# Four graph layers on one core: adjacency products first in layers 2 and 3, and transposes by VectorE blocks and DRAM in place of TensorE

## The chip, the core and the metric

The program runs on one core of a Trainium2 chip. A core has a matrix engine (TensorE, PE in the profile, with its weight loads as PEld), VectorE (DVE), ScalarE (ACT), GpSimd (POOL) and SyncE (SP), which here only issues DMAs. The metric is the device time of one execution in microseconds (us), as the median of three runs.

## The reference, cut to what matters

There are 32 graphs of 256 nodes with 256 features (`x`) and a 256x256 adjacency (`adj`) each. Four layers follow each other, and each ends in a residual and a layer norm:

```
x = layernorm(x + L0(x, adj))   # hypergraph convolution 256->512, relu, layer norm, convolution 512->256, + x
x = layernorm(x + L1(x, adj))   # three times adj @ (x @ W) + b, with relu after the first two
x = layernorm(x + L2(x, adj))   # relu(x @ Wa + (adj @ x) / deg @ Wb),  deg = row sums of adj
x = layernorm(x + L3(x, adj))   # y = x @ w; s = y @ a; A = exp(leaky(8 tanh((s_i + s_j)/8))) * adj
                                # A = A / rowsum(A) * rowsum(adj);  A @ x @ w
```

## The kernel before, in words

Each graph is 128 partitions by T=2 row tiles by 256 columns. LANES=4 graphs are in flight ("lanes", each with its own buffers and its own 2 PSUM banks), and eight rounds of four make up the 32 graphs. Every matrix product is done in 32-bit on operands split in two parts, a high one rounded to the matrix engine's format and a low one (the rest), as three products: high by high, high by low, low by high. So behind most products stand an ACT step that copies the high part out of PSUM (names with "h" at the end) and a DVE or POOL step that subtracts to get the low part (names with "l").

The work of one graph is a list of named steps for each engine (`STEPS_PE`, `STEPS_SC` for ACT, `STEPS_DV`, `STEPS_GP`), and a string of digits for each engine (`TURNS_PE` and so on) says whose lane's next step is played next; a "w" plays a set-up step from the `ONCE_` lists. `TURNS_SP` is the same for the loads and stores. The orders are written out by hand and fixed: an engine that waits for one lane holds up all that stand behind it in its string. Each step waits for the counters of the steps that it reads.

The steps that the change touches:

- `hT0`, `hT1` (`h_transpose`, L418): eight 128x128 transposes on TensorE turn the hidden layer `h` of layer 0 for the product with `W2` (`Pa`, `Pm`, `Pb`). `hTh0/1` (ACT, L615) and `hTl0/1` (DVE, L808) copy both parts out of PSUM into `big`.
- `x2T` and `x3T` (`cur_transpose`, L463): four transposes each turn the normalised rows between layers 1 and 2, and 2 and 3. `x2Th`, `x3Th` are ACT copies (L591), `x2Tl`, `x3Tl` DVE subtractions (L758).
- Layer 2: `S` = x2 @ Wb, evacuated by `Sh` (L621) and `Sl` (L840); `P1` = x2 @ Wa, copied by `P1c`; `agga`, `agg` = adj @ S.
- Layer 3: `Ya`, `Y` = x3 @ [w, v] with the score column v = w a; `Yh` (L625), `Yl` (L872), `s8` (L868); `s_row` spreads the scores over a row by two transposes; tanh, `leaky`, exp, `A`; then `R` = A @ Y.
- Small DVE steps on 128x2 columns: `nb` (L801, `shift`, four times a graph), `q` (L890), `s8`.
- The `root` steps (`rsh`, `rs1` to `rs4`, POOL, L1014) take the inverse square root for each layer norm.

Of the kernel before, what the change touches and what calls it, by code (L numbers as in the profile page):

```python
# [24 lines left out]
STEPS_PE = """Ka, K, Z, U1a, U0, U1, hT0, hT1, Pa, Pm, Pb, ya, y, Z1a, Z1, X1a, X1, S2a, S2, X2a, X2, S3a, S3, o3a, o3,
    x2T, Sa, S, P1, agga, agg, x3T, Ya, Y, s_row, Ra, R"""
ONCE_PE = """sums"""
TURNS_PE = """001102w000 1001321101 0102302012 2110202101 0320302010 1301012030 1212310130 0010012121 3230210301
# [12 lines left out]
    2033213103 02233"""  # L41
STEPS_SC = """aTh, BHh, xh, BHl, Kh, Zh, hTh0, h, hTh1, Vh, x1, x1h, Z1h, X1f, X1h, S2h, X2f, X2h, S3h, x2, x2Th, Sh, P1c,
    x3, x3Th, Yh, tanh, exp, Ah, out"""
ONCE_SC = """W1h, C1h, WTh, C2h, C3h, wh"""
TURNS_SC = """w001200101 12w0123323 3100wwww02 1110230012 0220031010 0101121030 1313020212 0102123010 1020221210
# [1010 lines left out]
```

## Time and profile before

| what | us |
|---|---|
| median of three runs (lowest to highest) | 931.18 (930.52 to 931.79) |
| the profiled execution, its own time | 931.4 |
| its span, from the first to the last instruction | 929.6 |

In the profile a line of a group says: line, engine, operation, out<-in, shapes, how many; then the busy time in us of all of them together, the mean ns of one, and the idle time of the engine in front of them. TensorE's instructions overlap, so a mean of theirs is longer than the step from one start to the next.

### The profile page before, as it was taken

What the parts mean: (1) busy time and instruction counts of PE and PEld (TensorE: products, weight loads), DVE (VectorE), ACT (ScalarE), POOL (GpSimd) and SP (SyncE); (2) the same over time, 40 slices, a digit from 0 to 9 for tenths busy, and PEclk for the clock granted to TensorE, in tenths of its full rate; (3) what the DMA queues carried; (4) which work ended last, traced back from release to release, by engine and by line L of the source; (5) the groups of instructions that cost most, each with busy time, mean ns of one, the idle gap of its engine ahead of it and who ended that gap; (6) DMA issues with size and microseconds to landing.
All of it is one profiled execution on the core that took longest, in us unless ns stands there. A gap on an engine that the chain in (4) does not pass through costs nothing.

```text
span 929.6 us, 18641 instructions
## 1 busy us (share of the span) xinstructions
PE 901.2 (97%) x7012; PEld 868.3 (93%) x7012; DVE 713.3 (77%) x2065; ACT 653.3 (70%) x1255; POOL 497.1 (53%) x596
## 2 busy tenths in 40 slices
PE   7999899999999999999999999999999999999994
PEld 7999899999999999999999999999999998889994
DVE  6856777787787787787787777787777776976486
ACT  6556677777777776777777677776777776774665
POOL 6644455545555545565545565644555553466513
PEclk9999999999999999999999999999999999999998
DMA  8000101110001110001111000111100110110001
GB/s 243 2 1 3 45 24 36 35 36 24 24 23 35 36 35 24 24 25 34 36 35 31 26 26 25 35 36 28 31 23 24 35 36 1 57 47 1 1 2 46
DMA packets 30058, 29.91 MB, mean 32 GB/s; under 512 B 2320, under 2 KB 29584, under 8 KB 29968
## 3 DMA queue, kind: packets, MB, share of 16 engines
q1 hardware_dynamic: 29968, 28.72, 10.2%
q8 instruction: 56, 0.92, 0.4%
q14 instruction: 34, 0.28, 0.1%
HBM read 20.32 MB, written 8.39 MB: 31 GB/s over the span
## 4 chain that ended last, share of the span: by engine, by line
PE 85%; ACT 6%; POOL 4%; DVE 3%; issue 1%; DMA 0%; POOLq 0%; ACTq 0%; SPq 0%; DVEq 0%
PE ps L320 78%; POOL op_low L943 3%; PE ps L418 3%; PE ps L463 3%; ACT hid L601 2%; ACT op_high L560 2%; PE ps L504 1%; DMA adj<-in_adjT_dram 0%; POOL big_low L943 0%; DVE stats L784 0%; DVE op_low L758 0%; ACT cur L539 0%; POOL small L1014 0%; DVE tmp L829 0%; ACT big_high L578 0%
## 5 line engine op out<-in xcount | busy, mean ns | idle before, releaser
L1014 POOL TENSOR_TENSOR small<-small,minus_half 128x2 f32<-128x2 f32 x160 | 111.8, 699 | 196.9 <-DVE small L793 196.7
L758 DVE TENSOR_TENSOR op_low<-ps,op_high 128x512 fp32r<-128x512 f32 x192 | 130.5, 682 | 81.4 <-ACT op_high L591 81.0
L591 ACT ACTIVATE op_high<-ps 128x512 fp32r<-128x512 f32 x192 | 113.7, 593 | 108.3 <-PE ps L320 91.0
L943 POOL TENSOR_TENSOR op_low<-hid,op_high 128x512 fp32r<-128x512 f32 x96 | 123.8, 1292 | 69.2 <-ACT op_high L560 69.1
L539 ACT ACTIVATE cur<-tmp,small 128x256 f32<-128x256 f32 x192 | 104.5, 593 | 29.1 <-DVE small L801 26.8
L943 POOL TENSOR_TENSOR rows_low<-cur,rows_high 128x512 fp32r<-128x512 f32 x64 | 76.6, 1198 | 81.4 <-ACT rows_high L554 77.1
L784 DVE BATCH_NORM_STATS2 stats<-tmp 128x6 f32<-128x256 f32 x256 | 95.9, 417 | 2.9
L601 ACT ACTIVATE hid<-ps,c_t 128x256 f32<-128x256 f32 x128 | 53.0, 466 | 44.6 <-PE ps L320 44.6
L560 ACT ACTIVATE op_high<-hid 128x512 fp32r<-128x512 f32 x96 | 60.4, 633 | 5.8 <-DVE hid L820 3.9
L943 POOL TENSOR_TENSOR aT_low<-adj,aT_high 128x512 fp32r<-128x512 f32 x32 | 41.3, 1291 | 40.2 <-ACT aT_high L546 40.2
L943 POOL TENSOR_TENSOR big_low<-hid,big_high 128x512 fp32r<-128x512 f32 x32 | 41.5, 1297 | 36.2 <-ACT big_high L569 36.2
L320 PE MATMUL ps<-WT_high,op_high 128*128 128x256 f32 x256 | 51.5, 283 | 0.7 <-ACT op_high L591 0.7
L320 PE MATMUL ps<-C_high,op_high 128*128 128x256 f32 x256 | 51.7, 284 | 0.3 <-ACT op_high L560 0.3
L320 PE MATMUL ps<-W2T_high,big_high 128*128 128x256 f32 x256 | 51.6, 283 | 0.0
L320 PE MATMUL ps<-WT_low,op_high 128*128 128x256 f32 x256 | 51.3, 281 | 0.0
L320 PE MATMUL ps<-W2T_low,big_high 128*128 128x256 f32 x256 | 51.2, 281 | 0.0
L320 PE MATMUL ps<-C_low,op_high 128*128 128x256 f32 x256 | 51.1, 281 | 0.0
L770 DVE SCALAR_TENSOR_TENSOR hid<-ps,small,b_t 128x512 f32<-128x512 f32 x64 | 45.4, 746 | 4.6 <-PE ps L320 4.5
L615 ACT ACTIVATE big_high<-ps 128x512 fp32r<-128x512 f32 x64 | 38.0, 593 | 15.5 <-PE ps L418 15.5
L320 PE MATMUL ps<-WT_high,op_low 128*128 128x256 f32 x256 | 46.1, 282 | 0.2 <-DVE op_low L758 0.2
L320 PE MATMUL ps<-C_high,op_low 128*128 128x256 f32 x256 | 43.4, 291 | 2.6
L320 PE MATMUL ps<-W2T_high,big_low 128*128 128x256 f32 x256 | 45.8, 280 | 0.0
(167 smaller groups left out, 2938.6 us busy)
## 6 DMA issues: line engine op xcount, KB each, us to landing
adj<-in_adjT_dram SPq DMA_DIRECT2D x32, 256.0 KB, 2.7
cur<-in_x_dram SPq DMA_DIRECT2D x32, 256.0 KB, 2.7
out_dram<-hid SPq DMA_DIRECT2D x32, 256.0 KB, 2.1
tmp<-in_C_dram SPq DMA_DIRECT2D x3, 256.0 KB, 8.4
raw_W<-in_W1T_dram SPq DMA_DIRECT2D x1, 512.0 KB, 3.7
raw_W<-in_W2T_dram SPq DMA_DIRECT2D x1, 512.0 KB, 7.1
raw_WT<-in_WT_dram SPq DMA_DIRECT2D x1, 512.0 KB, 7.6
b_t<-in_b_dram SPq DMA_DIRECT2D x1, 256.0 KB, 6.2
```

The source lines that it names most:

```text
L320: last = nc.tensor.matmul(d, left[i][:, k, m * P:(m + 1) * P], right[j][:, k, 0:cols], start=opens and (i, j) == passes[0] and k == ks[0], ...
L418: last = nc.tensor.transpose(bank[q][b][:, f % T, t * P:(t + 1) * P], h512[q][:, t, f * P:(f + 1) * P], ident[:, :])
L539: last = nc.scalar.activation(dst[q][:, t, :], tmp[q][:, t, :], ACT.Identity, bias=col(q, NB)[:, t:t + 1], scale=col(q, RS)[:, t:t + 1])
L560: nc.scalar.activation(op[q][0][:, :, :], hid[q][:, 0:T, :], ACT.Copy).then_inc(sc_done[q], 1)
L591: nc.scalar.activation(op[q][0][:, :, :], bank[q][0], ACT.Copy).then_inc(sc_done[q], 1)
L601: last = nc.scalar.activation(hid[q][:, f, :], bank[q][1][:, f, :], ACT.Relu, bias=bias[:, f:f + 1])
L615: nc.scalar.activation(big[q][0][:, T * b:T * b + T, :], bank[q][b], ACT.Relu).then_inc(sc_done[q], 1)
L758: nc.vector.tensor_tensor(op[q][1][:, :, :], bank[q][0], f32(op[q][0][:, :, :]), ALU.subtract).then_inc(dv_done[q], 1)
L770: nc.vector.scalar_tensor_tensor(h512[q][:, t, :], ps[q][:, t, :], col(q, DN)[:, t:t + 1], b1_t[:, :], ALU.mult, ALU.add).then_inc(dv_done ...
L784: last = nc.vector.bn_stats(st(q, which)[:, t, 0:6], tmp[q][:, t, :])
L943: return nc.gpsimd.tensor_tensor(dst, whole, f32(high), ALU.subtract)
L1014: nc.gpsimd.tensor_tensor(col(q, RS), mv(q)[:, :, 1], minus_half[:, :], ALU.pow)\
```

## The change

Layer 0: `h` is no longer turned on TensorE. DVE transposes it in 32x32 blocks inside the partitions (`hB0`, `hB1`, one for each row tile), SP stores the result in a DRAM scratch and loads it back with the blocks in crossed places, and ACT (`hTh`) and POOL (`hTl`, before on DVE) split it. The relu is done once for each tile (`h0`, `h1`) ahead of that. The `P` products are ordered by row tile, tile 1 first.

Layer 2: the product with the adjacency comes first. `GT` = (adj @ x2) transposed takes the rows of x2 as they stand (`x2h` on ACT, `x2l` on POOL), `GTh` and `GTl` evacuate it, and `agg` = GT @ Wb follows. `P1` still needs x2 transposed: DVE turns the rows `t2` from before the layer norm in blocks (`x2B`), they go through DRAM as `h` does, the scale of the norm is applied in `P1c`, and its mean is taken out by centring `Wa` once (`cWT`). The degree comes from the column of ones in `o3`.

Layer 3: `R` = (A @ x3) transposed, evacuated by `Rh`, `Rl`, then `O` = R @ w. The scores come from two DVE multiply-and-sum instructions on the rows before the norm (`sv`) against a centred row v; `s8` scales them.

The small steps `nb`, `s8`, `q` become two instructions on 128x1 columns with a scalar read through a pointer, in place of one on 128x2 with two tensors. `x1`, `root`, layer 1 and the first half of layer 0 stay. All orders are new.

```diff
+STEPS_PE = """Ka, K, Z, U1a, U1, U0, Pa, Pm, Pb, ya, y, Z1a, Z1, X1a, X1, S2a, S2, X2a, X2, S3a, S3, o3a, o3, GTa, GT,
+    agga, P1, agg, s_row, Ra, R, Oa, O"""
+STEPS_SC = """aTh, BHh, BHl, xh, Kh, Zh, h1, h0, hTh1, hTh0, Vh, x1, x1h, Z1h, X1f, X1h, S2h, X2f, X2h, S3h, x2, x2h,
+    x2Th, GTh, P1c, x3, tanh, x3h, exp, Ah, Rh, out"""
+STEPS_DV = """HT, Be, dmax, drec, Dn, Kl, Zl, Upre1, Upre0, hB1, hB0, bnh, aggrh, V, t1, bn1, aggr1, nb1, Z1l, S2l, S3l,
+    degc, t2, bn2, x2B, aggr2, nb2, rdeg, GTl, u, t3, bn3, aggr3, sv, nb3, s8, leaky, A, Rl, rrec, q, t4, bn4,
     aggr4, nb4"""
+STEPS_GP = """Bel, aTl, w_col, xl, xb, rsh, hTl1, hTl0, Vl, rs1, x1l, x1b, X1l, X2l, rs2, x2l, x2Tl, rs3, x3l, Al, rs4"""
+TURNS_SP = """w a0 x0 w a1 w w x1 w w w w w w w w w w H0 w h0 a2 G0 x2 g0 w a3 x3 H1 h1 G1 g1 H2 h2 G2 g2 t0 b0 H3 h3 G3
+    g3 a0 t1 b1 x0 o0 t2 b2 a1 H0 h0 G0 g0 x1 o1 t3 a2 b3 H1 h1 G1 g1 x2 o2 t0 a3 b0 H2 h2 G2 g2 x3 o3 t1 a0 b1
...
+            def blocks_away(q, it):
+                sp.wait_ge(*after("x2B", q, it))
+                sp.dma_start(scratch[q][:, :], turned[q]).then_inc(blocks_out[q], 16)
+            def blocks_home(q, it):
+                sp.wait_ge(blocks_out[q], it.count(16, 16))
+                sp.dma_start(crossed[q].rearrange("p (a e) -> p a e", a=S),
+                             scratch[q].rearrange("(a b) (s e) -> (b s) a e", b=B, s=S)).then_inc(blocks_back[q], 16)
...
+                    sp.dma_start(h_scratch[q][t][:, :], h_turned[q][:, t * FH:(t + 1) * FH]).then_inc(h_out[q][t], 16)
...
+                    sp.wait_ge(*after("bnh", q, it))
+                    sp.wait_ge(h_out[q][t], it.count(16, 16))
...
+            def wt_sums():
...
+                for k in range(T):
+                    last = nc.tensor.matmul(ps[3][:, 0, 0:F], ones[:, :], raw_WT[:, k, :], start=(k == 0),
...
-            def h_transpose(b):
...
-                            last = nc.tensor.transpose(bank[q][b][:, f % T, t * P:(t + 1) * P],
...
-            def cur_transpose(q):
...
+                **in_two(tiles0, rows.__getitem__, aT.__getitem__, N, ("x2h",), LEFT_HIGH, LEFT_LOW, "x2l", "GT"),
+                **in_two(tiles1, op.__getitem__, of([v[:, T:2 * T, :] for v in WTp]), F, ("GTh",), LEFT_HIGH,
+                         LEFT_LOW, "GTl", "agg", ("WT",)),
...
+                for t in range(T):
+                    last = nc.scalar.activation(hid[q][:, t, :], bank[q][0][:, t, :], ACT.Identity,
+                                                scale=col(q, RS)[:, t:t + 1])
...
-                    nc.vector.scalar_tensor_tensor(col(q, NB), mv(q)[:, :, 0], -1.0, col(q, RS), ALU.mult, ALU.mult)\
...
+                    for t in range(T):
+                        last = nc.vector.tensor_scalar(col(q, NB)[:, t:t + 1], mv(q)[:, t, 0:1], col(q, RS)[:, t:t + 1],
+                                                       -1.0, ALU.mult, ALU.mult)
...
+                    nc.vector.transpose(h_turned[q][:, t * FH:(t + 1) * FH].rearrange("p (s c b) -> p s c b", s=S, b=B),
+                                        h512[q][:, t, :].rearrange("p (c b s) -> p s c b", s=S, b=B))\
...
+            def raw_scores(q, it):
...
+                for t in range(T):
+                    last = nc.vector.scalar_tensor_tensor(hid[q][:, t, :], tmp[q][:, t, :], 0.125, v_row[:, :],
+                                                          ALU.mult, ALU.mult, accum_out=col(q, SRAW)[:, t:t + 1])
...
+            def hidden_low(t):
+                def step(q, it):
+                    pool.wait_ge(*after(f"hTh{t}", q, it))
+                    less(h_parts[q][t][1], h_home[q][t], h_parts[q][t][0]).then_inc(gp_done[q], 1)
```

## Rows read from the trace of the kernel before

**Rows 1.** The page's busy times: us, share of the span, instructions of each engine.

```profile
PE 901.2 (97%) x7012; PEld 868.3 (93%) x7012; DVE 713.3 (77%) x2065; ACT 653.3 (70%) x1255; POOL 497.1 (53%) x596
```

**Rows 2.** Windows: length, then busy us of each engine (instructions), clock, DMA share.

```profile
0.00:10.00 10.00, 5.60 (x24) 5.33 (x25) 4.59 (x16) 6.45 (x12) 5.99 (x52) 1.00 0.86 248
...
200.00:300.00 100.00, 99.55 (x797) 96.80 (x796) 79.52 (x236) 73.65 (x143) 56.83 (x64) 1.00 0.10 30
...
300.00:400.00 100.00, 99.52 (x784) 96.14 (x784) 79.78 (x235) 73.05 (x141) 52.07 (x58) 1.00 0.10 30
```

**Rows 3.** The chain that ended last, in order of time: start us, us, what.

```profile
121.54 8.38 PE ps L320 x68
...
406.58 0.44 PE ps L463 x4
...
419.18 0.87 PE ps L418 x8
...
730.10 8.37 PE ps L320 x68
```

**Rows 4.** Groups of instructions on TensorE: transposes and the set-up sums.

```profile
L463 PE MATMUL ps<-ident,cur 128*128 128x128 f32 x256 | 39.0, 275 | 0.7 <-ACT cur L539 0.7
L418 PE MATMUL ps<-ident,hid 128*128 128x128 f32 x256 | 34.9, 273 | 0.2 <-DVE hid L770 0.2
...
L347 PE MATMUL ps<-gW,ones 128*128 128x256 f32 x8 | 1.9, 379 | 0.0
```

**Rows 5.** Groups on VectorE: count, busy us, mean ns of one.

```profile
L758 DVE TENSOR_TENSOR op_low<-ps,op_high 128x512 fp32r<-128x512 f32 x192 | 130.5, 682 | 81.4 <-ACT op_high L591 81.0
...
L808 DVE SCALAR_TENSOR_TENSOR big_low<-ps,big_high 128x512 fp32r<-128x512 f32 x64 | 42.4, 662 | 0.1
...
L725 DVE TENSOR_SCALAR_CACHE_REDUCE op_high<-adj 128x256 fp32r<-128x256 f32 x64 | 23.9, 409 | 5.3 <-DMA adj<-in_adjT_dram 5.3
...
L801 DVE SCALAR_TENSOR_TENSOR small<-small 128x2 f32<-128x2 f32 x128 | 22.4, 175 | 27.2 <-POOL small L1014 27.1
...
L840 DVE TENSOR_TENSOR rows_low<-ps,rows_high 128x512 fp32r<-128x512 f32 x32 | 22.0, 686 | 10.0 <-ACT rows_high L621 10.0
...
L725 DVE DVE_READ_ACCUMULATOR op_high<-adj 128x1 f32 x64 | 5.0, 78 | 0.0
```

**Rows 6.** Groups on ScalarE.

```profile
L591 ACT ACTIVATE op_high<-ps 128x512 fp32r<-128x512 f32 x192 | 113.7, 593 | 108.3 <-PE ps L320 91.0 <-PE ps L463 17.2
...
L610 ACT ACTIVATE hid<-hid 128x1024 f32<-128x1024 f32 x32 | 34.0, 1062 | 2.3 <-PE ps L418 2.2
...
L578 ACT ACTIVATE big_high<-op_high,inv_count_high 128x256 fp32r<-128x256 f32 x64 | 28.8, 499 | 1.7 <-DVE inv_count_high L734 1.6
...
L554 ACT ACTIVATE rows_high<-cur 128x512 fp32r<-128x512 f32 x32 | 20.0, 626 | 0.1
```

**Rows 7.** Groups on GpSimd.

```profile
L943 POOL TENSOR_TENSOR op_low<-hid,op_high 128x512 fp32r<-128x512 f32 x96 | 123.8, 1292 | 69.2 <-ACT op_high L560 69.1
...
L943 POOL TENSOR_TENSOR rows_low<-cur,rows_high 128x512 fp32r<-128x512 f32 x64 | 76.6, 1198 | 81.4 <-ACT rows_high L554 77.1 <-ACT rows_high L550 4.2
```

**Rows 8.** DMA: the queue (packets, MB, share), and issues with KB and us to landing.

```profile
q1 hardware_dynamic: 29968, 28.72, 10.2%
...
adj<-in_adjT_dram SPq DMA_DIRECT2D x32, 256.0 KB, 2.7
...
out_dram<-hid SPq DMA_DIRECT2D x32, 256.0 KB, 2.1
...
raw_W<-in_W2T_dram SPq DMA_DIRECT2D x1, 512.0 KB, 7.1
```

**Rows 9.** Timeline of VectorE and GpSimd around 824 us: start us, us, engine, instruction.

```profile
824.00 0.16 DVE L886 RECIPROCAL small<-ps 128x2 f32<-128x2 f32 x1
824.20 0.77 DVE L890 TENSOR_TENSOR small<-small 128x2 f32<-128x2 f32 x1
...
823.65 1.29 POOL L1000 TENSOR_TENSOR tmp<-cur,b_t 128x512 f32<-128x512 f32 x1
```

More of the change, by code:

```diff
@@ L27 @@
-ONCE_PE = """sums"""
-TURNS_PE = """001102w000 1001321101 0102302012 2110202101 0320302010 1301012030 1212310130 0010012121 3230210301
[12 rows of a table removed]
[L41 to L45, printed above, removed]
[9 rows of a table removed]
-    0212332121 3233012023 2133131122 0032123103 3021201312 3102023023 313023"""
@@ L56 @@
-STEPS_DV = """HT, Be, dmax, drec, Dn, Kl, Zl, Upre0, Upre1, bnh, hTl0, aggrh, hTl1, V, t1, bn1, aggr1, nb1, Z1l, S2l, S3l,
-    t2, bn2, aggr2, nb2, x2Tl, Sl, degc, rdeg, u, t3, bn3, aggr3, nb3, x3Tl, s8, Yl, leaky, A, rrec, q, t4, bn4,
-    aggr4, nb4"""
-ONCE_DV = """W1l, g2, centre, W2h, W2l, b2half, bb, va, vs, vh, vl"""
-TURNS_DV = """00w1122000 0w0111133w w00www1001 0102222011 112000w023 23331ww022 w112123101 3023000021 2022303330
[15 rows of a table removed]
-    0220333233 3"""
-STEPS_GP = """aTl, Bel, w_col, xl, rsh, xb, Vl, rs1, x1l, X1l, X2l, x1b, rs2, rs3, Al, rs4"""
@@ new lines, in o3_start, with o3_end, p1_product @@
+            def o3_start(q, it):
+                pe.wait_ge(*after("S3h", q, it))
+                product(banks(q)[1:], aT[q], rows[q], T, F + 2, passes=RIGHT_HIGH, stop=False)\
+                    .then_inc(pe_done[q], 1)
+            def o3_end(q, it):
+                pe.wait_ge(*after("S3l", q, it))
+                product(banks(q)[1:], aT[q], rows[q], T, F + 2, passes=RIGHT_LOW, start=False)
+                product(banks(q)[:1], aT[q], rows[q], T, F + 2).then_inc(pe_done[q], 1)
+            def p1_product(q, it):
+                weights_split(it, "WT")
+                pe.wait_ge(*after("x2Tl", q, it))
+                pe.wait_ge(*after("GTl", q, it))
+                left = [[v[:, t, :, :] for v in x2_T[q]] for t in range(T)]
+                for t in range(T):
+                    for i, j in ((0, 0), (0, 1), (1, 0)):
+                        for k in range(T):
+                            last = nc.tensor.matmul(bank[q][0][:, t, :], left[t][i][:, k, :], WTp[j][:, k, :],
+                                                    start=t == 0 and (i, j, k) == (0, 0, 0),
+                                                    stop=t == T - 1 and (i, j, k) == (1, 0, T - 1))
+                last.then_inc(pe_done[q], 1)
@@ new lines, in mixed @@
+            def mixed(q, passes, start=True, stop=True):
+                for m in range(T):
+                    for i, j in passes:
+                        for k in range(T):
+                            last = nc.tensor.matmul(
+                                bank[q][0][:, m, :], x3_left[m][q][i][:, k, :], AP_[q][j][:, k, :],
+                                start=start and m == 0 and (i, j) == passes[0] and k == 0,
+                                stop=stop and m == T - 1 and (i, j) == passes[-1] and k == T - 1)
+                return last
@@ L889, in r_scale @@
                 own(q, "rrec", it)
[L890 removed]
+                for t in range(T):
+                    last = nc.vector.tensor_scalar(col(q, QQ)[:, t:t + 1], col(q, RREC)[:, t:t + 1],
+                                                   col(q, DEG)[:, t:t + 1], None, ALU.mult)
+                last.then_inc(dv_done[q], 1)
             def t4(q, it):
@@ L1023, in _ @@
                 "aTl": adj_low, "Bel": count_low, "w_col": w_column, "xl": rows_low("xh"), "xb": x_and_bias,
-                "rsh": root("aggrh"), "Vl": hid_low("Vh"), "rs1": root("aggr1"), "x1l": rows_low("x1h"),
+                "rsh": root("aggrh"), "Vl": hid_low("Vh"), "rs1": root("aggr1"), "x1l": rows_low("x1h"), "x2l": rows_low("x2h"), "x3l": rows_low("x3h"),
+                "x2Tl": x2_turned_low, "hTl0": hidden_low(0), "hTl1": hidden_low(1),
                 "x1b": x1_and_bias, "X1l": hid_low("X1h"), "X2l": hid_low("X2h"), "rs2": root("aggr2"),
```

370 lines of the change are left out of this document (238 added, 132 removed), and 81 rows, old and new, of tables (TURNS_DV, TURNS_GP, TURNS_PE, TURNS_SC).

## The prediction

> **What bounds the kernel now.** I read the page's busy times first, to see which engine is full; then the windows, since a share of the whole span mixes ramps and steady state; then the chain of waits, the groups, the DMA issues and, for one point, the timeline.
>
> TensorE is busy 97% of the span, DVE 77%, ACT 70%, POOL 53% [rows 1]. In the middle TensorE works 99.5 of 100 us and the others 80, 73 and 52 to 57 [rows 2]: TensorE is the bound, and the rest of the kernel hangs on it only in the ramps. The chain shows the period: the same stretch of 68 products starts at 121.54 and, 22 graphs later, at 730.10 [rows 3], so one graph takes (730.10 - 121.54)/22 = 27.66 us; 32 of them are 885 us, and some 44 us are ramps. In one period the other engines work (mean of the two steady windows [rows 2]): DVE 22.03, ACT 20.29, POOL 15.06 us.
>
> **TensorE's part.** Per graph the kernel before issues 200 products and 18 transposes. After it I count 200 products (P 24, y 12, Z1 to S3 60, o3 12, GT 12, agg 12, P1 12, R 12, O 12, K 8, Z 12, U 12) and two transposes (`s_row`). The order of multiplication changes nothing in their number: what goes is 16 transposes. On the chain four take 0.44 us and eight 0.87 us [rows 3], so 2 x 0.44 + 0.87 = 1.75 us a graph and 56.0 us in 32. The groups' busy times, whose ends overlap with the products behind them, give 39.0 + 34.9 = 73.9 us [rows 4]; that is the upper end, and I take the chain's, because it counts from start to start. New in the set-up are two sums over ones (four took 1.9 us [rows 4]: 0.95) and two transposes (0.22): 1.2 us.
>
> **What the other engines get.** The gain stands only if none of them needs more than 27.66 - 1.75 = 25.9 us a graph.
>
> DVE loses `hTl0/1` (2 x 0.662), `x2Tl`, `x3Tl` (2 x 0.682), `Sl` and `Yl` (2 x 0.686): 4.06 us. It gains `GTl`, `Rl` (1.36); a second instruction in six small steps, priced at the 78 ns of the shortest one that follows another (0.47; the other end is a full 175 ns each, 1.05); `sv`, two multiply-and-sum passes over 256 columns like L725's, with their accumulator reads, 2 x (0.409 + 0.078) = 0.97 [rows 5]. That makes 22.03 - 4.06 + 1.36 + 0.47 + 0.97 = 20.77 us. Then come three block transposes of 512 columns, which no row shows. The lower end is one pass over 512 columns, 0.66 to 0.69 us [rows 5]; the upper one is two passes, 1.36, if a block has to be filled before it is emptied. I take 0.68, as one instruction with one input: 22.8 us. By the upper end it is 24.9. The Trainium skill (VectorE: DVE Perf Modes, The three transpose paths) gives 311 ns for a 128x128 transpose of 2-byte elements; four of these, as an estimate, are 1.24 us and would make DVE 24.5 us.
>
> There is a second load on DVE. At 824.20 the small step `q`, with two inputs in SBUF, took 0.77 us instead of its usual sixth of a microsecond, and ended with the POOL instruction that had begun at 823.65 and lasted 1.29; the reciprocal in front of it, under the same POOL instruction but with its input in PSUM, took 0.16 [rows 9]. So a DVE instruction with two SBUF inputs can be held until POOL is done. The change takes that form away from the small steps (one tensor and a pointer) and brings it in `sv`, twice; `leaky` has it already. POOL's share grows: 15.06 + three lows of 1.29 (`hTl0/1`, `x2Tl`) + two of 1.20 (`x2l`, `x3l`) [rows 7] = 21.3 us, 83% of a period. Three held instructions, each meeting POOL 83% of the time with half of 1.29 left, cost 3 x 0.83 x 0.65 = 1.6 us: DVE 24.4 us. The bounds are 0 and 3 x 1.29. The Trainium skill (SBUF — State Buffer, Who interferes with whom) states the same as a rule: two SBUF inputs on DVE against a POOL instruction that reads SBUF, and the second to start waits for all of the first. By that rule alone, with the low end of the transposes, DVE comes to 24.4 us and stays under 25.9; without it, to 22.8.
>
> ACT: eight copies out of PSUM become six (-1.19), the two `hTh` come from SBUF (0.626 for 0.593, +0.07), `x2Th` +0.63, `x2h` and `x3h` +1.25, two relus for one (2 x 0.626 - 1.062 = +0.19), `P1c` in two scaled halves (2 x 0.499 - 0.593 = +0.41) [rows 6]: 20.29 + 1.35 = 21.6 us. POOL 21.3, as above. So DVE, ACT and POOL come to 88 to 95%, 84% and 83% of a period that TensorE still sets. I cost their new work at nothing; if the cover fails, the excess over 25.9 us counts 32 times.
>
> **The trips through DRAM.** Per graph three stores of 256 KB and three loads; a store of that size landed in 2.1 us, a load in 2.7 [rows 8]: 4.8 us a trip, 12 at the outer end if the load takes the 7.1 us of a crowded set-up load and the store nearly as long. The queue's load is small: 28.7 MB take 10.2% of the DMA engines [rows 8], and 192 x 0.262 = 50 MB more make about 28%, or twice the added part if its 512-byte pieces cost as much as the 1 KB ones now. The trip of `h` stands in the graph's own chain: block transpose, store, load, `hTh`, `hTl`, `Pm`, `Pb`. The trip of x2 starts at `t2` and runs beside bn2, aggr2, rs2, nb2, x2, x2h, x2l, GT, GTh, so it ends about when `GTl` does. What hides them is the other three lanes. A graph has 4 x 25.9 = 103.6 us between its starts; all its work set end to end, with nothing overlapped, is 25.9 + 24.4 + 21.6 + 21.3 us and two trips of 4.8, 102.8 us, and much of that overlaps (high and low halves, statistics beside products). So the lanes are long enough. What is not elastic is the order. SP's queue now interleaves `H h G g t b` with the loads `a x` and stores `o`; SP waits at each, so behind a late `b0` stand the next lane's `H`, and behind that its x and a. On ACT, POOL and TensorE the steps `hTh`, `hTl` and `Pa` hold up the three other lanes' steps behind them.
>
> **The ramps.** In the first 10 us TensorE works 5.6 [rows 2]. The first graph's trip stands nearly bare there, until the second lane has products to give: I take 4 us (bounds 0 and two trips, 9.6). At the end four graphs run together as before; layer 3 loses x3's transposes and Y ahead of the scores and gets R's evacuation and O behind them, which about balance: 0.
>
> **In steady state** the order is fuller than before. I allow 0.2 us a graph that TensorE waits more than now: 6.4 us (bounds 0 and 1 us, 32).
>
> **The sum**, against the profiled execution's span of 929.6: 929.6 - 56.0 + 1.2 + 4 + 6.4 = 885.2. Around the span lay 931.4 - 929.6 = 1.8 us: 887.0. That execution was 0.2 us above the median of the runs shown (931.18), so the forecast is 887 us.
>
> **The rivals.**
> *Late trips (slower).* The fixed orders assume some time for a trip; each microsecond by which `hTh` or `x2Th` gets its data later, and which no other lane's step ahead of it covers, is lost on TensorE once a graph, 32 us in all. It decides at (931.2 - 887)/32 = 1.4 us a graph. For it: set-up loads took 7.1 us in company, SP issues in order, and the pieces are smaller and land across partitions. Against it: 10% of DMA use now, 28% or a little more then. With 2 us a graph the time is 887 + 64 = 951.
> *DVE becomes the bound.* With two passes for a transpose it needs 20.77 + 4.09 + 1.6 = 26.5 us, 0.6 over TensorE's: 887 + 19 = 906. It makes the kernel slower only above (27.66 - 20.77 - 1.6)/3 = 1.76 us for one transpose. For it: the strided reading, and POOL at 83%. Against it: nothing near 1.8 us for 512 columns stands in the rows.
> *More than the chain shows.* If the transposes cost their busy time, 73.9 us, and the ramps nothing, it is 931.2 - 73.9 + 1.2 + 6.4 = 865.
> *It doesn't do what it says* only in part: two transposes in 18 stay.
>
> **The numbers.** Forecast as summed, within 868 to 905: 0.70. DVE bound: 0.09, of which 0.01 slower. Late trips: 0.15, of which 0.10 slower, 0.03 within 0.2% (what a measurement here can just tell from no change) and 0.02 still faster. Below 868: 0.06. So faster 0.70 + 0.06 + 0.08 + 0.02 = 0.86, same 0.03, slower 0.11. The range 866 to 922 takes in the DVE-bound case and leaves out the late trips beyond 1.1 us a graph (about 0.13) and a little below (0.05).
>
> **What would show it.** The period between equal stretches of TensorE near 26.0 us; its steady windows at 99% or close; the transpose group at 0.65 to 0.75 us with 96 instructions; DVE at 88 to 95% and `sv` with some instructions near a microsecond; landings of the scratch loads near 3 us. Wrong: TensorE waiting for `hTh` or `x2Th` behind a DMA in each period; a DVE with no idle time; TensorE's busy time down by clearly more or less than 55 us.

## The result and the profile after

The changed kernel takes 918.98 us (median of four runs, 914.85 to 920.7) against 931.39 (930.52 to 931.79) for the kernel before: a ratio of 0.9861, 95% interval 0.9827 to 0.9896. It is faster by 12.4 us, where 44 were forecast; the time lies in the range, near its upper end. The profiled execution took 920.7 us, its span is 918.8. It is the longest of the four, whose spans run from 912.9 to 918.8 us; a few microseconds in what follows lie within that spread.

The page of the kernel after, busy times, TensorE's clock in 40 slices, and the chain by engine; below them two groups of issues:

```profile
PE 863.1 (94%) x6506; PEld 816.6 (89%) x6506; DVE 775.8 (84%) x2359; ACT 688.5 (75%) x1351; POOL 706.8 (77%) x758
...
PEclk8999999999999999999999999999999999999988
...
PE 47%; DVE 26%; DMA 12%; ACT 9%; issue 4%; POOL 2%; SPq 0%; POOLq 0%; DVEq 0%; ACTq 0%
...
hid<-h_blocks SPq DMA_DIRECT2D x64, 256.0 KB, 3.1
...
hid<-blocks SPq DMA_DIRECT2D x32, 256.0 KB, 2.8
```

TensorE runs 506 instructions fewer (16 x 32, less the six of the set-up), but its share fell from 97% [rows 1] to 94%: it no longer works nearly all the time. The loads from the scratch land in about 3 us, as forecast.

Windows of the kernel after: length, busy us of TensorE, weight load, DVE, ACT, POOL, then clock, DMA share, GB/s.

```profile
200.00:300.00 100.00, 97.55 (x764) 93.23 (x763) 87.64 (x272) 79.97 (x159) 81.09 (x83) 1.00 0.29 91
300.00:400.00 100.00, 97.41 (x750) 92.36 (x749) 89.02 (x275) 78.88 (x155) 81.19 (x82) 1.00 0.29 96
```

DVE at 88 to 89%, ACT at 79 to 80% and POOL at 81% are close to the forecast (88 to 95, 84, 83). Yet TensorE waits 2.5 us in 100 where it waited half a microsecond [rows 2].

The period, from the first instruction of `HT` (L859) of the ninth graph to that of the 25th, is (636.64 - 208.52)/16 = 26.76 us. Timeline of VectorE after, at the two ends:

```profile
208.52 0.41 DVE L859 TENSOR_SCALAR_CACHE_REDUCE op_high<-adj 128x256 fp32r<-128x256 f32 x1
...
636.64 0.41 DVE L859 TENSOR_SCALAR_CACHE_REDUCE op_high<-adj 128x256 fp32r<-128x256 f32 x1
```

By the forecast's price of the transposes, 1.75 us, it would be 27.66 - 1.75 = 25.91; so 0.85 us a graph is missing where 0.2 was allowed (part of it is that price, see below). The period before, from the same instructions, is (647.01 - 204.53)/16 = 27.655. What lies outside 32 periods, called the ramps here, was 929.6 - 32 x 27.655 = 44.6 us and is 918.8 - 32 x 26.758 = 62.6: 18.0 more, where set-up and ramps together were to cost 5.2. Of the 18.0 us, 11.2 lie ahead of the ninth graph and 6.8 behind the start of the 25th (eight periods taken off on either side). Period and ramps, taken the same way, stand for every run below. Each comes from one profile, and ramps of kernels that differ only in steady state lie up to 6 us apart (e2, e8 and e16 against the kernel after), so a few microseconds of ramp in the table decide nothing by themselves.

Where the loss comes from in steady state is seen in the chain that ended last (start us, us, what). Before, it was a row of products [rows 3]; after, it leaves TensorE:

```profile
279.66 1.04 DVE raw_W L951
...
280.75 0.94 DVE raw_W L951
...
281.80 0.65 DVE op_low L892
...
282.52 1.20 DVE stats L914 x2
...
283.73 0.37 SPq L353
...
284.20 4.70 DMA hid<-h_blocks
...
288.92 0.03 ACT big_high L736
...
289.46 0.59 ACT op_high L711
...
290.09 1.70 PE ps L393 x12
```

The row is two block transposes (`hB`), another lane's low part, then `bnh` (L914), on which the load waits; the second of two loads, issued 0.4 us apart, lands after 4.70 us; ACT stands at `hTh` for it with another lane's `S2h` (L711) behind it; and TensorE's `X2a` gets its operand 1.05 us late. The trips are late as the rival had it, in some periods: over the whole run ACT waited 21 times for one of the 64 loads of `h`, 21.8 us in all, 27 times for x2, and TensorE 17 times behind ACT's copies. The waits of the kernel after (us in total, times, longest):

```profile
ACT big_high L736 <- DMA hid<-h_blocks: 21.8, 21, 3.0
...
ACT K_high L685 <- DMA hid<-blocks: 17.8, 27, 3.1
PE ps L393 <- ACT op_high L711: 12.8, 17, 2.1
```

### The profile page after: what moved, and what is told of

The parts are those of the page before. It is cut to its first block, busy times and chain, and to the rows that moved or that the text cites. A ratio compares the mean times of both kernels' runs of the same rounds, so it can differ in the third digit from the quotient of the medians.

```text
span 918.8 us, 18524 instructions
## 1 busy us (share of the span) xinstructions
PE 863.1 (94%) x6506; PEld 816.6 (89%) x6506; DVE 775.8 (84%) x2359; ACT 688.5 (75%) x1351; POOL 706.8 (77%) x758
## 4 chain that ended last, share of the span: by engine, by line
PE 47%; DVE 26%; DMA 12%; ACT 9%; issue 4%; POOL 2%; SPq 0%; POOLq 0%; DVEq 0%; ACTq 0%
PE ps L393 35%; PE ps L508 7%; DMA hid<-h_blocks 5%; DVE stats L921 3%; DVE op_low L892 3%; PE ps L569 3%; DVE hid L989 2%; DVE tmp L972 2%; PE ps L578 2%; DMA hid<-blocks 2%; DMA h_blocks<-raw_W 1%; DVE raw_W L951 1%; DVE hid L1038 1%; POOL small L1194 1%; DVE hid L1043 1%
## 5 line engine op out<-in xcount | busy, mean ns | idle before, releaser
L1111 POOL TENSOR_TENSOR rows_low<-cur,rows_high 128x512 fp32r<-128x512 f32 x128 | 160.9, 1257 | 76.5 <-ACT rows_high L666 73.5
L1194 POOL TENSOR_TENSOR small<-small,minus_half 128x2 f32<-128x2 f32 x160 | 113.4, 709 | 62.8 <-DVE small L930 61.6
L1111 POOL TENSOR_TENSOR big_low<-hid,big_high 128x512 fp32r<-128x512 f32 x96 | 123.4, 1294 | 26.5 <-ACT big_high L736 20.5
L1111 POOL TENSOR_TENSOR op_low<-hid,op_high 128x512 fp32r<-128x512 f32 x96 | 123.1, 1290 | 13.2 <-ACT op_high L673 12.8
L711 ACT ACTIVATE op_high<-ps 128x512 fp32r<-128x512 f32 x160 | 93.5, 588 | 30.6 <-PE ps L393 27.5
L721 ACT ACTIVATE hid<-ps,c_t 128x256 f32<-128x256 f32 x128 | 53.1, 466 | 21.6 <-PE ps L393 21.3
L673 ACT ACTIVATE op_high<-hid 128x512 fp32r<-128x512 f32 x96 | 60.5, 630 | 7.8 <-DVE hid L963 5.9
L666 ACT ACTIVATE rows_high<-cur 128x512 fp32r<-128x512 f32 x96 | 61.0, 635 | 1.8
L736 ACT ACTIVATE big_high<-hid 128x512 fp32r<-128x512 f32 x64 | 39.2, 631 | 22.2 <-DMA hid<-h_blocks 21.8
L393 PE MATMUL ps<-aT_high,rows_high 128*128 128x256 f32 x256 | 52.1, 285 | 3.6 <-ACT rows_high L666 3.6
L939 DVE TENSOR_SCALAR small<-small 128x1 f32<-128x1 f32 x256 | 42.0, 206 | 13.1 <-POOL small L1194 13.0
L393 PE MATMUL ps<-aT_low,rows_high 128*128 128x256 f32 x256 | 51.4, 282 | 0.0
L730 ACT ACTIVATE hid<-hid 128x512 f32<-128x512 f32 x64 | 40.0, 625 | 14.3 <-DVE hid L906 14.2
L1111 POOL TENSOR_TENSOR K_low<-hid,K_high 128x512 fp32r<-128x512 f32 x32 | 41.5, 1296 | 8.3 <-ACT K_high L685 7.7
L393 PEld LDWEIGHTS ps<-aT_high,rows_high 128*128 128x128 f32 x256 | 41.5, 191 | 6.6 <-ACT rows_high L666 4.4
```

The costliest lines, as they stand in the source:

```text
L393: last = nc.tensor.matmul(d, left[i][:, k, m * P:(m + 1) * P], right[j][:, k, 0:cols], start=opens and (i, j) == passes[0] and k == ks[0], ...
L666: nc.scalar.activation(rows[q][0][:, :, 0:F], cur[q][:, :, :], ACT.Copy).then_inc(sc_done[q], 1)
L673: nc.scalar.activation(op[q][0][:, :, :], hid[q][:, 0:T, :], ACT.Copy).then_inc(sc_done[q], 1)
L711: nc.scalar.activation(op[q][0][:, :, :], bank[q][0], ACT.Copy).then_inc(sc_done[q], 1)
L721: last = nc.scalar.activation(hid[q][:, f, :], bank[q][1][:, f, :], ACT.Relu, bias=bias[:, f:f + 1])
L1111: return nc.gpsimd.tensor_tensor(dst, whole, f32(high), ALU.subtract)
```

## The experiments

All on the changed kernel unless said otherwise; ratios are to the kernel before on the same chip. "Ramps" is the span less 32 periods.

| run | us | ratio (95%) | period | ramps |
|---|---|---|---|---|
| before | 931.39 | 1 | 27.66 | 44.6 |
| after | 918.98 | 0.9861 (0.9827 to 0.9896) | 26.76 | 62.6 |
| e1 no trip of h | 908.09 | 0.9756 (0.9731 to 0.9782) | 26.37 | 60.5 |
| e2 no trip of x2 | 914.49 | 0.9811 (0.9777 to 0.9846) | 26.67 | 56.9 |
| e3 no trips | 904.38 | 0.9707 (0.9685 to 0.9729) | 26.25 | 62.3 |
| e4 short transposes | 910.81 | 0.9775 (0.9759 to 0.9791) | 26.39 | 62.7 |
| e5 S2h first | 918.84 | 0.9860 (0.9846 to 0.9875) | 26.78 | 60.5 |
| e6 own buffer | 916.17 | 0.9833 (0.9817 to 0.9849) | 26.71 | 58.5 |
| e7 POOL's order | 922.44 | 0.9892 (0.9869 to 0.9915) | 26.78 | 62.8 |
| e8 dense transposes | 912.86 (one run) | | 26.71 | 56.3 |
| e9 early lanes | 926.15 | 0.9940 (0.9920 to 0.9961) | 26.88 | 65.1 |
| e10 e3, scores in PSUM | 898.06 | 0.9640 (0.9619 to 0.9662) | 26.03 | 64.1 |
| e11 dense, own buffer, scores in PSUM | 904.38 | 0.9706 (0.9686 to 0.9725) | 26.16 | 65.9 |
| e12 e11, early lanes | 906.16 | 0.9728 (0.9712 to 0.9744) | 26.19 | 69.6 |
| e13 e11, sums later | 900.52 | 0.9669 (0.9648 to 0.9689) | 26.17 | 64.1 |
| e14 e11, filled start | 901.45 | 0.9677 (0.9664 to 0.9690) | 26.16 | 62.5 |
| e15 e11, both | 898.81 | 0.9654 (0.9640 to 0.9668) | 26.18 | 58.9 |
| e16 small steps as before | 961.58 | 1.0324 (1.0309 to 1.0340) | 28.27 | 56.9 |
| e17 scores in PSUM | 911.11 | 0.9774 (0.9760 to 0.9787) | 26.50 | 61.1 |
| e18 before, with pointer steps | 938.60 | 1.0077 (1.0064 to 1.0089) | 27.91 | 43.8 |

**The trips (e1 to e3).** SP leaves out the stores and loads; ACT splits what is there, so the rows are not turned over. The lines are from e3; e1 skips `HhGg` and e2 `tb`, and without the trip of x2 `x2B` writes where ACT reads.

```diff
             for turn in names(TURNS_SP):
+                if turn[0] in "HhGgtb":
+                    continue
...
-                    act.wait_ge(h_back[q][t], it.count(16, 16))
+                    act.wait_ge(*after("bnh", q, it))
```

> The changed kernel without the trip of the hidden layer through DRAM (its four transfers a graph are left out, and ACT splits h as it stands, not transposed; the block transposes on DVE stay). Theory 'late trips': in the changed kernel's steady state (26.76 us a graph, of which about 0.86 us more than the work of TensorE and the waits of before explain) ACT waits for the load of h with another lane's copies queued behind it; without the trip the period falls to 26.0 to 26.3 us and the time by 15 to 25 us to 895 to 905. Theory 'DVE': the longer DVE steps (transposes 1.10 us, small steps 0.205 us each, held sv) make everything late; the period stays above 26.6 and the time above 912.

> The changed kernel without the trip of x2 (store and load left out; ACT splits the block-transposed rows as they stand). 'Late trips': the waits of ACT on this load are 9.9 us in 16 steady graphs against 7.2 us for h, but x2Th has GTh behind it and more cover: 3 to 12 us less than 919, 907 to 916. 'DVE': 919 within 3.

> Both trips left out. 'Late trips': period 25.9 to 26.1 us, time 885 to 898, and TensorE's idle time in the steady windows back under 1%. 'DVE': period still above 26.5, time above 908. If the ramps are due to trips too, the start of the seventh graph moves from 154.8 us to under 150.

Without any trip the period falls by 0.51 us and the time by 14.6 us; without that of `h` alone it falls by 10.9, without that of x2 by 4.5 (there the interval overlaps with that of the kernel after). So of the 0.85 us missing a graph the trips account for 0.51, and 0.34 stay without them. The ramps are as long in sum, 62.3 us, and the ninth graph starts no earlier (208.75 us against 208.52): the loss at the start is not the trips'. Behind the 25th graph e3 takes 4.6 us less. TensorE's windows of e3 showed what was left, 0.26 to 0.28 us in nearly each period ahead of `Ka`, which waits for POOL's `w_col`.

**Earlier trips (e4 to e8).** e4 transposes a quarter of the columns (the rest of `h` and x2 is not turned); e5 moves `S2h` ahead of another lane's `hTh0` in ACT's order; e6 loads `h` back into the buffer it left from, so that the load needn't wait for `bnh`; e7 puts `aTl` ahead of `Bel` on POOL; e8 lets the transposes read 32 neighbouring columns (features come out permuted).

```diff
-                    nc.vector.transpose(h_turned[q][:, t * FH:(t + 1) * FH].rearrange("p (s c b) -> p s c b", s=S, b=B),
-                                        h512[q][:, t, :].rearrange("p (c b s) -> p s c b", s=S, b=B))\
+                    nc.vector.transpose(h_turned[q][:, t * FH:t * FH + P], h512[q][:, t, 0:P])\     # e4
+                                        h512[q][:, t, :].rearrange("p (c s b) -> p s c b", s=S, b=B))\   # e8
...
-                    sp.wait_ge(*after("bnh", q, it))                                                 # e6
...
-STEPS_GP = """Bel, aTl, w_col, xl, xb, rsh, hTl1,
+STEPS_GP = """aTl, Bel, w_col, xl, xb, rsh, hTl1,                                                   # e7
```

> The three block transposes on DVE cut to a quarter (128 of 512 columns are transposed, the rest is left as it was; all transfers stay). This takes about 2.4 us of DVE's work a graph and brings the stores forward by 0.8 to 1.6 us. 'DVE': period 26.0 or less, time 890 to 900. 'Late trips' expects a gain too, since trips start earlier, but only part of it: 902 to 912, with ACT still waiting for the loads.

> The changed kernel with one swap in ACT's order: wherever the copy of the hidden layer's first tile (hTh0, which waits for the load) stands right in front of another lane's S2h, S2h goes first. Trips, DVE and everything else as they are. 'Late trips hold the other lanes' steps on ACT': TensorE's waits of about 1.1 us at X2a go, period from 26.76 to 26.4 to 26.6, time 907 to 914. 'DVE' or 'trip itself on the lane's own chain': the wait only moves to Pm, 919 within 3.

> The load of h lands in the buffer that the block transposes had written, so that it needn't wait for the statistics bnh that read the old h; only the store's landing is waited for. 'Late trips': loads start 0.5 to 1.5 us earlier, one of them before the other, and the period falls to 26.4 to 26.55 as without the trip (26.37), time 908 to 913. If landing times and not the start are what is late, 919 within 3.

> GpSimd's steps at a graph's start in the order aTl, Bel, w_col, as before the change (the change has Bel first, which waits for DVE's count). In the run without trips TensorE still stood 0.4 us a graph in front of Ka until w_col had ended on GpSimd. If GpSimd standing behind DVE there is the second part of the steady loss: 0.25 to 0.4 us a graph, period 26.4 to 26.5, time 907 to 912. If Ka then waits for something else at the same time: 919 within 3.

> The block transposes read 32 neighbouring columns instead of every fourth one (the data then land in another order, so the product with W2 and P1 sees permuted features). Strided reading as the cause of 1.10 us: 0.65 to 0.75 us for one. Two passes in any case: 1.05 to 1.15 us.

The transposes of `hB` in the group view (count, busy us, mean ns) of after, of e8 and of e4, one fence each:

```profile
L951 DVE STREAM_TRANSPOSE raw_W<-hid 128x512 f32<-128x512 f32 x32 | 35.2, 1112 | 0.1
```

```profile
L951 DVE STREAM_TRANSPOSE raw_W<-hid 128x512 f32<-128x512 f32 x32 | 22.3, 698 | 1.0 <-ACT hid L730 0.7
```

```profile
L951 DVE STREAM_TRANSPOSE raw_W<-hid 128x128 f32<-128x128 f32 x32 | 9.5, 298 | 3.0 <-ACT hid L730 3.0
```

One pass over 512 columns costs 0.70 us, as the prediction took it, if neighbouring columns are read; with every fourth one it costs 1.11. e4, with the trips in place, wins 0.36 us a graph, where leaving the trips out wins 0.51. That fits trips that begin earlier, but e4 also takes 2.4 us a graph off DVE, and by itself it cannot tell the two apart. The two reorderings gain nothing, against what was expected of them. In e5 ACT waited 10.5 us for `h` instead of 21.8, but TensorE as long as before: 12.2 us that the trace calls "issue" and 4.1 behind `op_high`, where it was 2.4 and 12.8; in e7 the gap ahead of `Ka` shrank from 0.26 to 0.17 us while others grew. e6 and e8 alone take only 0.05 us each off the period.

**The held instruction (e10, e17).** In both `t3` stays in PSUM, and `sv`, `bn3` and `x3` read it there; e10 leaves out the trips besides, as e3.

```diff
-                nc.vector.scalar_tensor_tensor(tmp[q][:, :, :], bank[q][1], 0.0, cur[q][:, :, :],
+                nc.vector.scalar_tensor_tensor(bank[q][1], bank[q][1], 0.0, cur[q][:, :, :],
...
-                    last = nc.vector.scalar_tensor_tensor(hid[q][:, t, :], tmp[q][:, t, :], 0.125, v_row[:, :],
+                    last = nc.vector.scalar_tensor_tensor(hid[q][:, t, :], bank[q][1][:, t, :], 0.125, v_row[:, :],
```

> The kernel of e3 (no trips through DRAM; ACT splits h and x2 without turning them over) in which t3 is left in PSUM and sv reads it there, so that sv no longer has two inputs in SBUF. Period in e3 26.24 us, of which 0.27 us is TensorE waiting ahead of Ka for POOL's w_col. If sv, held by POOL, makes DVE late and Be, Bel and w_col with it: the gap ahead of Ka shrinks to under 0.1 us, the period is 25.95 to 26.1 us, the time 897 to 900 us. Rival, the gap is POOL's own order (Bel, aTl, w_col behind the lows): the period stays at 26.2 to 26.25 and the time at 903 to 905 us.

> The changed kernel with one edit: t3 stays in PSUM and sv, bn3 and x3 read it there, so that sv has one input in SBUF and one in PSUM. If sv's hold behind POOL (0.65 us mean, up to 1.5) is a loss of its own, of the size that e10 showed without the trips (6 us): 911 to 914 us, period 26.5 to 26.6, sv at 0.41 us each with no long ones. If it only takes the place of another wait while the trips are late: 917 to 919 us.

The hold that [rows 9] showed once is found in the kernel after too, where `sv` meets a large POOL instruction. The median `sv` is not held (0.42 us), the longest takes 1.50. Timeline, VectorE and GpSimd:

```profile
876.50 1.45 DVE L1024 SCALAR_TENSOR_TENSOR hid<-tmp,v_row 128x256 f32<-128x256 f32 x1
877.88 0.08 DVE L1024 DVE_READ_ACCUMULATOR hid<-tmp,v_row 128x1 f32 x1
877.88 1.50 DVE L1024 SCALAR_TENSOR_TENSOR hid<-tmp,v_row 128x256 f32<-128x256 f32 x1
...
876.38 1.29 POOL L1111 TENSOR_TENSOR op_low<-hid,op_high 128x512 fp32r<-128x512 f32 x1 [0.20 <-ACT op_high L673]
877.63 1.47 POOL L1111 TENSOR_TENSOR K_low<-hid,K_high 128x512 fp32r<-128x512 f32 x1
```

Each of these two `sv` ends 0.28 us after the POOL instruction that was under way when it began. The groups of `sv` in after and in e17:

```profile
L1024 DVE SCALAR_TENSOR_TENSOR hid<-tmp,v_row 128x256 f32<-128x256 f32 x64 | 39.1, 645 | 0.2 <-issue 0.2
```

```profile
L1026 DVE SCALAR_TENSOR_TENSOR hid<-ps,v_row 128x256 f32<-128x256 f32 x64 | 23.3, 401 | 0.2 <-issue 0.2
```

With one input in PSUM none is held (0.425 us at most). `bn3`, `t3` and `x3`, which the edit moves to PSUM as well, change by less than 0.03 us each, so the gain is `sv`'s. e17 gains 7.9 us and 0.26 us of the period. In e10 the gap ahead of `Ka` is gone, TensorE works 399.34 of 400 us, and the period is 26.03: with trips and hold out, the forecast's 25.91 is missed by 0.12, of which TensorE waits 0.04. Windows of e3, e10 and e11:

```profile
200.00:600.00 400.00, 396.05 (x3086) 378.91 (x3085) 359.62 (x1111) 324.49 (x639) 330.96 (x335) 1.00 0.10 31
```

```profile
200.00:600.00 400.00, 399.34 (x3111) 382.08 (x3110) 354.77 (x1118) 326.09 (x645) 331.13 (x338) 1.00 0.10 31
```

```profile
200.00:600.00 400.00, 397.82 (x3095) 380.21 (x3094) 335.87 (x1113) 324.20 (x640) 329.19 (x336) 1.00 0.30 93
```

**Together (e11).** e6, e17 and e8's dense reading; for the last one the rows of W1 (with b1) and the first half of WT's rows are laid out permuted to match.

> Three edits to the changed kernel together, with the reference's output: the block transposes read 32 neighbouring columns (the weights' rows and columns laid out to match), the loads of h come back into the buffer they left from, without a wait for bnh, and t3 stays in PSUM for sv. DVE's work a graph falls by 3 x 0.41 us of transposes and by the holds of sv. If the steady loss is trips that begin late because of DVE: the three add up, the period falls from 26.76 to 26.3 or 26.4 us, the time is 905 to 909 us. Rival, a trip that begins earlier meets other transfers and lands at the same moment: the period stays above 26.6 and the time is 911 to 914 us.

The period falls by 0.60 us with the trips in place, more than the sum of the three alone (0.05 + 0.05 + 0.26), and the time by 14.6 us. ACT waits 6.6 us for `h` instead of 21.8, and 8.5 for x2 instead of 17.8. The rival, a trip that lands at the same moment whenever it begins, is out. The trips, 0.47 us a graph beside a free `sv` (e17 less e10), still cost 0.13 here (e11 less e10).

**The small steps (e16, e18).** e16 undoes their pointer form in the kernel after, e18 brings it into the kernel before.

```diff
-                    for t in range(T):
-                        last = nc.vector.tensor_scalar(col(q, NB)[:, t:t + 1], mv(q)[:, t, 0:1], col(q, RS)[:, t:t + 1],
-                                                       -1.0, ALU.mult, ALU.mult)
-                    last.then_inc(dv_done[q], 1)
+                    nc.vector.scalar_tensor_tensor(col(q, NB), mv(q)[:, :, 0], -1.0, col(q, RS), ALU.mult, ALU.mult)\
+                        .then_inc(dv_done[q], 1)
```

> The changed kernel with one part undone: nb, s8 and q are one instruction over 128x2 with two SBUF inputs again, not two over 128x1 with a pointer. DVE saves some 0.15 us in each of six small steps, 0.9 us a graph, but the one instruction can be held until POOL's is done. If the pointer form pays by escaping the hold: period 26.8 to 27.0, time 920 to 926 us. Rival, DVE's time counts more than the hold: period 26.5 to 26.7, time 912 to 917 us. If neither matters, 919 us.

> The kernel before with the small steps nb and q in the pointer form, two instructions over 128x1 each, and nothing else of the change. Its small steps are held seldom (mean 174 ns, nine in ten under 220), so if the form pays only where POOL is busy, DVE does some 0.75 us a graph more beside a TensorE that sets the period: 930.5 to 932 us, same as before. If the form pays by itself: 926 us or less. If DVE's chain is so tight there that its extra work is felt: 933 us or more.

The form is worth 42.6 us, over three times what the whole change gains; e16's first theory had expected 1 to 7. Groups of `nb` in after, then in e16, with two lines of e16's timeline behind:

```profile
L939 DVE TENSOR_SCALAR small<-small 128x1 f32<-128x1 f32 x256 | 42.0, 206 | 13.1 <-POOL small L1194 13.0
```

```profile
L938 DVE SCALAR_TENSOR_TENSOR small<-small 128x2 f32<-128x2 f32 x128 | 117.2, 915 | 13.5 <-POOL small L1186 13.4
...
239.22 1.14 DVE L938 SCALAR_TENSOR_TENSOR small<-small 128x2 f32<-128x2 f32 x1 [0.19 <-POOL small L1186]
...
239.15 1.19 POOL L1103 TENSOR_TENSOR rows_low<-cur,rows_high 128x512 fp32r<-128x512 f32 x1
```

`nb` waits for POOL's `rs`; in the lines shown POOL has begun its next large instruction by the time `nb` starts, and `nb` with two SBUF inputs ends with it. The mean is 0.92 us instead of the 0.17 of [rows 5]. The two pointer instructions, 0.33 us the pair, are not held (0.217 us at most for one). In the kernel before POOL is busy 52 to 57 us in 100 [rows 2] instead of 81, the same step is held seldom, and there the pointer form costs: e18 is slower by 6.9 us, 0.25 us a graph. A likely reason is that `nb2` and `nb3` stand on the way to the transposes of x2 and x3: ACT's wait for the small steps rose, and in the period after 308 us the two groups of four transposes took 0.47 and 0.49 us to the next start instead of 0.44 and 0.37. That is some 0.15 of the 0.25; no run isolates it. Waits of ACT between 200 and 647 us, before and e18:

```profile
ACT cur L539 <- DVE small L801: 3.4, 16, 0.2
```

```profile
ACT cur L539 <- DVE small L802: 10.1, 30, 0.4
```

**The ramps (e9, e12 to e15).** Windows of the start, before and after:

```profile
20.00:30.00 10.00, 10.00 (x59) 8.71 (x59) 8.56 (x17) 7.95 (x16) 4.84 (x6) 1.00 0.22 74
30.00:40.00 10.00, 10.00 (x79) 9.53 (x78) 8.38 (x24) 4.23 (x8) 8.06 (x8) 1.00 0.01 2
```

```profile
10.00:20.00 10.00, 8.13 (x40) 7.35 (x40) 7.59 (x15) 5.35 (x12) 7.97 (x8) 0.68 0.80 211
20.00:30.00 10.00, 6.57 (x37) 5.76 (x36) 8.07 (x15) 3.61 (x6) 5.17 (x4) 1.00 0.66 202
30.00:40.00 10.00, 8.22 (x55) 7.21 (x53) 8.81 (x22) 6.59 (x13) 7.02 (x9) 1.00 0.43 142
```

After, TensorE is not filled at 20 to 40 us, and between 10 and 20 its granted clock is 0.68, part of it at 1.2 GHz, behind an idle gap of 4.0 us (5.63 to 9.63). Before, the gap at the same place was 3.41 us, and the clock stayed at 1.00. The clock falls near the end too. Windows after, then before:

```profile
880.00:900.00 20.00, 16.24 (x110) 15.14 (x110) 18.43 (x62) 15.08 (x32) 10.76 (x11) 0.83 0.09 27
```

```profile
880.00:900.00 20.00, 20.00 (x172) 19.99 (x170) 16.28 (x51) 10.99 (x21) 5.31 (x6) 1.00 0.01 2
```

At 888.02 us TensorE resumes behind a gap of 3.15 us, at 0.50 for the next 4 us. From 800 to 820 us and from 820 to 840 the clock is 0.83 and 0.91, where it was 1.00 before. No run fills these gaps.

e9 brings lanes 2 and 3 forward, the loads of their adjacency included, e12 does so in e11 with `bb` earlier on DVE; e13 moves `sums2`, which waits for `bb`; e14 fills two gaps with products that nobody reads; e15 does both. In TensorE's order (step/lane) and code:

```diff
- ... U0/0 sums Z/1 sums2 U1a/1 U1/1 U0/1 Pa/0 ...
+ ... U0/0 sums Z/1 Ka/2 K/2 sums2 U1a/1 U1/1 U0/1 Pa/0 ...       # e9, e12; HT, Be, aTh, BH, Bel, w_col alike
+ ... U0/0 sums Z/1 U1a/1 U1/1 U0/1 sums2 Pa/0 ...                # e13, e15
-FIRST_PRODUCTS = 10
+FIRST_PRODUCTS = 18                                              # e14, e15; and 4 more ahead of Z/0
```

> Only the first turns of the fixed orders change: lanes 2 and 3 load their adjacency ahead of the first trip of h, and HT, Be, aTh, BHh, BHl, Bel, aTl, w_col, Ka and K of lane 2 (HT and Be of lane 3) are put ahead of the first graphs' hidden layer, so that TensorE has products of a third graph while the first trip is under way. Nothing in steady state changes. If the late start of lanes 2 and 3 (31.8 and 44.1 us, before 9.4 and 19.2) is what the start loses: the gap of 3.4 us at 25 us is mostly filled, the seventh graph starts 3 to 5 us earlier than 154.8, and the time is 914 to 916 us. Rival, the start is set by the set-up's loads and the order of the weights' preparation: the gap only moves, the seventh graph starts within 1 us of 154.8, and the time is 918 to 920 us.

> The kernel of e11 with the early lanes of e9 and the bias product bb ahead of W2h and W2l in DVE's set-up. If start and steady state are separate losses: the gain over e11 is that of e9 over the changed kernel plus up to 3 us for the sums' wait for bb, 900 to 905 us. Rival, the start is set by loads: within 1 us of e11.

> The kernel of e11 (904.38 us, ratio 0.9706 to the kernel before) with one turn of TensorE's order moved: the set-up sums over WT (sums2), which wait for bb, stand behind the second graph's U1a, U1 and U0 instead of ahead of them. If these sums' wait is what the start loses: the gap of 2.9 us at 26 us shrinks to 1 to 1.5 us, every later start of a graph comes 1.5 to 2.5 us earlier, and the ratio is 0.968 to 0.969. Rival, the second graph's hidden layer waits for DVE's set-up work anyway (Zl of lane 1 stands behind W2h): the gap only changes its name, and the ratio stays at 0.970 to 0.971.

> The kernel of e11 with products that nobody reads put into two of TensorE's idle gaps of the set-up: 18 first products over ones instead of 10 (0.46 us each, for the gap of 3.7 us at 5.6 us), and 4 of them ahead of the first Z (for the 2.1 us at 11.4 us). If the half clock of the start (granted clock 0.54 between 10 and 20 us) comes of these gaps: the clock stays at 1.0 there, the seventh graph starts 2 to 4 us earlier than 156.7 us, and the ratio is 0.967 to 0.969. Rival, TensorE at 1.2 GHz in that stretch was waiting for the other engines anyway: the clock stays up, the start does not move by more than 1 us, and the ratio stays at 0.970 to 0.971.

> The edits of e13 and e14 together. If both are losses of their own: a ratio of 0.964 to 0.967, some 898 to 901 us. If the start is set by the work of DVE, ACT and POOL in the set-up and neither TensorE's order nor its clock: 0.969 to 0.971.

e9 is slower, but it is no clean test of the late lanes. Lane 2's `HT` now stands ahead of the first graph's hidden layer, and DVE waits there for the adjacency, whose load SP issues at 16.9 us behind those of the set-up:

```profile
25.16 0.42 DVE L883 TENSOR_SCALAR_CACHE_REDUCE op_high<-adj 128x256 fp32r<-128x256 f32 x1 [5.50 <-DMA adj<-in_adjT_dram]
```

`sums2` then waits 5.8 us instead of 3.4, and the seventh graph starts at 165.4 us instead of 154.8. In e12 the same wait is 5.26 us. Whether late lanes cost anything stays open. Against e11, e13's sums come later, and the second graph's hidden layer, which never needed them, starts at 25.92 us instead of 30.57; the seventh graph starts at 153.9 us against e11's 156.7. e14's clock stays up between 10 and 20 us (it is 0.91 in the next 20), window of e11 first:

```profile
10.00:20.00 10.00, 7.94 (x34) 7.23 (x34) 6.94 (x14) 5.26 (x11) 6.91 (x8) 0.54 0.64 212
```

```profile
10.00:20.00 10.00, 7.42 (x48) 6.36 (x47) 6.64 (x15) 5.69 (x12) 8.13 (x9) 1.00 0.66 217
```

and its seventh graph starts at 153.4. Alone, the intervals of e13 and e14 just touch that of e11; both together (e15) stand clear of it, start the seventh graph at 152.0 us, and make the fastest version that leaves nothing out, 898.81 us: 2.2% under the kernel after, 3.5% under that before. Of the 7 us that e15's ramps are shorter than e11's, 4.9 lie ahead of the ninth graph; the other 2.2 lie behind the 25th, which neither edit touches.

## Why the prediction was right in direction and wrong in size

- *TensorE's part* was right in kind and too high in size: 56.0 us, 1.75 a graph. The prediction took the chain's 0.44, 0.44 and 0.87 us [rows 3] as counted from start to start. They are not. The timeline of TensorE before, at the same groups:

```profile
406.42 0.60 PE L463 MATMUL ps<-ident,cur 128*128 128x128 f32 x4
406.78 0.50 PE L320 MATMUL ps<-op_high,K_high 128*128 128x256 f32 x2
...
418.58 0.60 PE L463 MATMUL ps<-ident,cur 128*128 128x128 f32 x4
419.02 1.04 PE L418 MATMUL ps<-ident,hid 128*128 128x128 f32 x8
419.81 0.72 PE L320 MATMUL ps<-rows_high,big_low 128*128 128x258 f32 x4
```

  From start to start that is 0.36 + 0.44 + 0.79 = 1.59 us. TensorE's busy time of a graph agrees. Before, it was (window below) 398.28/400 of 27.66, 27.54 us; in e10, with hardly a wait, it is 399.34/400 of 26.03, 25.99 us, or 1.55 less.

```profile
200.00:600.00 400.00, 398.28 (x3160) 386.22 (x3159) 317.50 (x931) 294.93 (x568) 220.11 (x248) 1.00 0.10 30
```

  So 50.9 us were to be had, not 56.0, and what is lost in steady state is 26.76 - (27.66 - 1.59) = 0.69 us a graph, not 0.85. On the page TensorE's busy time fell by 38.1 us, clearly less than 55, which the prediction had named as a sign of being wrong.
- *What the other engines get* held in its sums, for DVE partly by luck. In 200 to 600 us DVE works 353.2 us of 400, 23.6 a graph (forecast 24.4), ACT 21.3 (21.6), POOL 21.8 (21.3). The terms inside were off both ways: a transpose took 1.10 us, not 0.68, which adds 1.3 us a graph; the holds came to 0.24 us for each `sv` and 0.06 for `leaky` (0.77 against 0.71 before), not 0.54 each, which takes off 1.1. (POOL's share, 21.3 of 25.9, is 82%, not 83; nothing hangs on it.)
- The step that failed is what was drawn from these sums: "I cost their new work at nothing", with **0.2 us a graph** allowed in steady state. It measured 0.69 (6.4 us became 22.1). An engine under the period in its sum still hands each result on late. 0.51 us of it are the trips (e3); 0.22 to 0.26 us is `sv` held behind POOL (e10, e17). That is a little more than 0.69, since e10 also lacks most of the 0.12 us a graph that TensorE waited before. The trips cost less when the transposes are short and the load needn't wait for `bnh` (e4, e11), so they begin late. That this, and not DVE's load as such, is what counts is argued: in e10 the slow transposes stay, and TensorE hardly waits. So the rival of the late trips was at work, below the 1.4 us from which it turns the sign, and not in each period.
- **The ramps** are the other term mis-sized: 5.2 us with the set-up became 18.0, past the bound of 9.6 + 1.2. The reason given, a bare first trip, was wrong: without trips (e3) the ninth graph starts no earlier. The sums' place in TensorE's order and the clock at the start account for some 5 us (e15 against e11). The rest stays open: even e15's ramps, 58.9 us, are 14.3 longer than those before. The end, priced at 0, is 6.8 us of the 18.0; late trips (e3 takes 4.6 us less there) and the clock that falls behind TensorE's gaps are candidates.
- Together: 929.6 - 50.9 + 22.1 + 18.0 = 918.8, the span. It closes by the way period and ramps are defined, so it proves none of the terms. The span fell by 10.8 us where 44.4 were summed; of the 33.6 between, 5.1 are the price of the transposes, 15.7 the steady state and 12.8 the ramps.
- *The small steps* were priced as a cost of 0.47 us on DVE. The prediction had the mechanism ("the change takes that form away from the small steps") but took the 0.17 us of before as the alternative; beside the fuller POOL it is 0.92 (e16). The Trainium skill (SBUF — State Buffer, Who interferes with whom) has the rule that a DVE instruction with two SBUF inputs contends with a GpSimd one that reads SBUF. The runs agree with it in both directions: with the second SBUF input `nb` takes 0.92 us (e16), and without it `sv` falls from 0.645 to 0.401 us (e17).
- *DVE becomes the bound*: no; it was idle 12% of the time. *More than the chain shows*: no.
